# A decoder layer with experts: block results added to token rows by accumulating DMAs

**Profiler page.** How to read it: one execution, slowest core, us unless ns; L and a number is a source line. 1 busy time by engine, 2 the same in 40 slices (tenths; PEclk the granted TensorE clock), 3 DMA queues, 4 the chain that set the end, 5 groups by cost and what they waited for, 6 DMA issues and landing times. The chain is left out here.

```text
span 766.3 us, 12935 instructions
## 1 busy us (share of the span) xinstructions
PE 591.6 (77%) x3976; PEld 376.4 (49%) x3984; DVE 538.8 (70%) x881; ACT 438.5 (57%) x838; POOL 248.7 (32%) x268
## 2 busy tenths in 40 slices
PE   3458788887986978879867672848999999999730
PEld 1234454454544544545443331327888888887300
DVE  4626789588697796886977544856877877875476
ACT  3134665666667566666666534036777777786132
POOL 1041433333333343333333120024333233230673
PEclk9878999899999999999999986768999999999955
DMA  8001010010200200931003000345899999994575
GB/s 268 0 1 55 1 56 0 15 56 1 68 0 0 68 0 14 286 97 55 0 0 111 0 15 19 109 143 201 308 325 328 333 319 336 325 315 143 161 218 194
DMA packets 31836, 94.73 MB, mean 124 GB/s; under 512 B 4992, under 2 KB 5632, under 8 KB 28096
## 3 DMA queue, kind: packets, MB, share of 16 engines
q1 hardware_dynamic: 25920, 75.77, 29.3%
q0 software_dynamic: 5888, 18.62, 7.7%
HBM read 73.66 MB, written 20.71 MB: 123 GB/s over the span
## 5 line engine op out<-in xcount | busy, mean ns | idle before, releaser
L991 POOL TENSOR_TENSOR q_e<-q_e,qrec 128x512 f32<-128x512 f32 x64 | 66.8, 1043 | 144.5 <-DVE qrec L851 142.5
L1597 DVE SCALAR_TENSOR_TENSOR w_l<-gu_raw,w_h 128x1024 f16<-128x1024 f32 x52 | 61.4, 1222 | 44.9 <-ACT w_h L1380 44.0
L1683 POOL DMA_INDIRECT xg<-x_rows,at_x x52 | 51.2, 985 | 43.0 <-POOL at_x L1680 43.0
L464 PE MATMUL px<-ident,q_e 128*128 128x128 f32 x256 | 44.0, 298 | 23.1 <-POOL q_e L991 21.8
L625 ACT ACTIVATE k_e<-pk,kmx 128x512 f32<-128x512 f32 x64 | 44.0, 688 | 23.1 <-DVE kmx L832 22.4
L653 ACT ACTIVATE x_q<-px 128x512 f32<-128x512 f32 x64 | 37.9, 592 | 31.1 <-PE px L464 15.7
L464 PEld LDWEIGHTS px<-ident,q_e 128*128 128x128 f32 x256 | 31.1, 150 | 49.8 <-POOL q_e L991 32.9
L645 ACT ACTIVATE q_e<-q_e 128x512 f32<-128x512 f32 x64 | 40.4, 632 | 24.7 <-DVE q_e L841 24.7
L1380 ACT ACTIVATE w_h<-gu_raw 128x1024 f16<-128x1024 f32 x52 | 51.8, 1045 | 0.0
L985 POOL TENSOR_TENSOR prob<-prob,arec 128x1024 f32<-128x1024 f32 x16 | 32.5, 2036 | 58.8 <-DVE arec L810 58.8
L846 DVE TENSOR_REDUCE qsum<-q_e 128x8 f32<-128x512 f32 x64 | 43.3, 676 | 8.7 <-ACT q_e L645 8.6
(11 more groups left out here) (233 smaller groups left out, 1570.9 us busy)
## 6 DMA issues: line engine op xcount, KB each, us to landing
gu_raw<-wgu_dram SPq DMA_DIRECT2D x26, 1024.0 KB, 6.3
dn_raw<-wdn_dram SPq DMA_DIRECT2D x26, 512.0 KB, 7.7
y_rows<-ysb SPq DMA_DIRECT2D x52, 192.0 KB, 6.9
y_rows<-zero SPq DMA_DIRECT2D x1, 6144.0 KB, 28.5
xt_st<-xt_dram SPq DMA_DIRECT2D x8, 256.0 KB, 2.8
ctx_st<-ctx_dram SPq DMA_DIRECT2D x8, 256.0 KB, 3.9
x_st<-x_dram SPq DMA_DIRECT2D x8, 256.0 KB, 2.9
ctxt_st<-ctxt_dram SPq DMA_DIRECT2D x8, 256.0 KB, 2.7
```

The source lines that it names most:

```text
L464: mm = pe.transpose(px[:, 512 + 128 * t:640 + 128 * t], q_e[:, u % 2, 128 * t:128 * t + 128], ident[:])
L991: pool.tensor_tensor(q, q, qrec[:, u, :].unsqueeze(2).to_broadcast([128, XH, XD]), ALU.mult).then_inc(s_qnorm, 1)
L1597: dve.scalar_tensor_tensor(w_l[:, s, lo:hi], gu_raw[:, s, lo:hi], WS, w_h[:, s, lo:hi], ALU.mult, ALU.subtract).then_inc(s_gul, 1)
L1683: pool.indirect_dma_start(xg[0:LANES, q], None, x2_rows, bass.IndirectOffsetOnAxis(ap=at_x[0:LANES, q:q + 1], axis=0)).then_inc(s_ldx[q], 16)
```

**Starting point.**

| what | value |
|---|---|
| time, median of three | 767.88 us |
| profiled execution, its own time | 768.16 us |
| its span | 766.3 us |
| PE, DVE, ACT, POOL busy | 591.6, 538.8, 438.5, 248.7 us |
| first gate/up matmul of the block loop | at 519.4 us |
| last block result written from PSUM (L1391) | 709.4 us, 0.59 long |
| store of a block result (y_rows<-ysb), issue to landing, median | 6.9 us |
| gathers of results (L1706), POOL busy | 33.7 us in 32 |
| statistics of two tiles (L1667, 128x512) | 1.28 us |

**Computes.**

```python
x = layernorm(x + attn(x))
x = layernorm(x + xattn(x, ctx))
# _L0_ffn_ref, x: (1024, 512), E=16, TOPK=4, I=256
scores = sigmoid(x @ gate_w.T) + bias
topk_w, topk_idx = top_k(scores, TOPK)
topk_w = topk_w / (sum(topk_w, -1, keepdims=True) + 1e-20)
cw = sum(one_hot(topk_idx, E) * topk_w[..., None], axis=1)
g = einsum('th,eih->eti', x, Wg)
u = einsum('th,eih->eti', x, Wu)
z = silu(g) * u
zw = z * cw.T[:, :, None]
out = einsum('eti,ehi->th', zw, Wd)
out = out + silu(x @ Sg.T) * (x @ Su.T) @ Sd.T
x = layernorm(x + out)
```

**Change tried.** Two buffers of token rows in DRAM, one for each sub-tile, are zeroed instead of the unused part of y_rows. ScalarE's copy from PSUM scales each lane by the weight of its choice; these weights by lane and tile (share) are built by 32 more matmuls from two tables, the f16 part and the rest of wk. GpSimd adds each 96-row result to the rows of its tokens by an indirect DMA with compute_op=add; an add waits for the landing of the add to the same buffer in the block before. Vacant lanes get a row number past the tokens; token numbers begin at 1 for that. Behind the loop SyncE waits for all adds and loads the two buffers, and VectorE adds both to xres, tile by tile. The shared expert of tiles 4 and 5 moves ahead of the loop, while the first token rows are gathered.

```diff
-        y_rows = nc.dram_tensor("y_rows", (TILES * LANES, H), F32, kind="Internal").ap()
+        sum_rows = [nc.dram_tensor(f"sum_rows{a}", (B * S + 128, H), F32, kind="Internal").ap() for a in range(SUBS)]
...
 SyncE, in pair() and behind the loop
-                        if h == 0 and not first:
-                            for q in (SUBS, SUBS + 1):
-                                store(p - 1, q)
-                        if h == 1:
-                            for q in (0, 1):
-                                store(p, q)
...
+                for sent in s_sty:
+                    sp.wait_ge(sent, 16 * n)
+                for t in range(PAIRS):
+                    for a in range(SUBS):
+                        sp.dma_start(SUM[a][:, t], sum_rows[a][128 * t:128 * t + 128]).then_inc(s_yg[t], 16)
...
 TensorE, ahead of the loop
                 mm.then_inc(s_ids, 1)
+                pe.wait_ge(s_share_h, 1)
+                pe.wait_ge(s_share_l, 1)
+                for k in range(PAIRS * TOPK):
+                    mm = pe.matmul(pa[0:LANES, 512:512 + 2 * TILES], at_lane[:, k, :], at_share[:, k].rearrange("p i t -> p (i t)"),
+                                   start=(k == 0), stop=(k == PAIRS * TOPK - 1))
+                mm.then_inc(s_shp, 1)
+                shared(NEXT)
...
-                pe.wait_ge(s_acc, len(EARLY))
+                pe.wait_ge(s_acc, NEXT[-1] + 1)
+                pe.wait_ge(s_share, 3)
...
 ScalarE
+                    if i == 0:
+                        act.wait_ge(s_share_h, 1)
+                        act.wait_ge(s_share_l, 1)
                     act.activation(part, part, ACT.Copy, scale=token[:, i:i + 1]).then_inc(s_put_act, 1)
...
-                    act.activation(ysb[0:LANES, q], YB[q % 2][0:LANES], ACT.Copy, scale=1 / (WS * ZS)).then_inc(s_yo, 1)
+                    act.activation(ysb[0:LANES, q], YB[q % 2][0:LANES], ACT.Copy,
+                                   scale=share[0:LANES, bass.ds(2 * SUBS * p + q, 1)]).then_inc(s_yo, 1)
...
 VectorE, ahead of the loop, behind the lane tables
+                        dve.scalar_tensor_tensor(at_share[:, :, 1, :], at_tile[:], SHARE_LO,
+                                                 wk_d[:].unsqueeze(2).to_broadcast([128, n, TILES]), ALU.mult,
+                                                 ALU.mult).then_inc(s_share_l, 1)
...
 VectorE, behind the loop
-                            dve.scalar_tensor_tensor(xres[:, t, :], yg[:, m % 8], wk[:, t, k:k + 1], xres[:, t, :],
-                                                     ALU.mult, ALU.add).then_inc(s_add, 1)
...
+                def total3(t):
+                    dve.wait_ge(s_yg[t], 16 * SUBS)
+                    dve.wait_ge(s_acc, t + 1)
+                    for a in range(SUBS):
+                        if a == 1:
+                            dve.wait_ge(s_add, 2 * t + 1)
+                        dve.tensor_tensor(xres[:, t, :], SUM[a][:, t], xres[:, t, :], ALU.add).then_inc(s_add, 1)
+                    dve.wait_ge(s_add, 2 * t + 2)
+                    dve.bn_stats(st3[:, t, :], xres[:, t, :]).then_inc(s_stat3, 1)
...
 GpSimd
+                def add_y(b, h, sub, earlier):
+
+                    q = SUBS * h + sub
+                    t = SUBS * b + sub
+                    pool.tensor_copy(at_y[0:LANES, q:q + 1], ids[0:LANES, bass.ds(t, 1)]).then_inc(s_stage_y, 1)
+                    pool.wait_ge(s_stage_y, t + 1)
+                    pool.wait_ge(s_yo, t + 1)
+                    if due(earlier):
+                        pool.wait_ge(s_sty[SUBS * (1 - h) + sub], 16 * earlier)
+                    pool.sem_inc(s_passed, 1)
+                    pool.indirect_dma_start(sum_rows[sub], bass.IndirectOffsetOnAxis(ap=at_y[0:LANES, q:q + 1], axis=0),
+                                            ysb[0:LANES, q], None, compute_op=ALU.add).then_inc(s_sty[q], 16)
+
+                def pair(p, first, last):
+                    for h in range(2):
+                        if not last:
+                            pool.wait_ge(s_xt, 2 * SUBS * p + SUBS * h + SUBS)
+                            pool.sem_inc(s_passed, 1)
+                            for sub in range(SUBS):
+                                t = 2 * SUBS * p + SUBS * h + 2 * SUBS + sub
+                                load_x(t, SUBS * h + sub, t)
+                        if not (first and h == 0):
+                            for sub in range(SUBS):
+                                add_y(2 * p + h - 1, 1 - h, sub, p)
...
-                for m in range(PAIRS * TOPK):
-                    c = TOPK * (m // 8 * 2 + m % 2) + m % 8 // 2
-                    if m >= 8:
-                        pool.wait_ge(s_add, m - 7)
-                    pool.indirect_dma_start(yg[:, m % 8], None, y_rows,
-                                            bass.IndirectOffsetOnAxis(ap=slot_i[:, c:c + 1], axis=0)).then_inc(s_yg[m % 8], 16)
```

More of the change, by code:

```diff
@@ L43 @@
 LEAST = -(-B * S * TOPK // (2 * BLOCK))
-SEL_STEP, PAIRS_STEP, ROWS_STEP, TABLES_STEP = 9, 23, 27, 36
+SEL_STEP, PAIRS_STEP, ROWS_STEP, TABLES_STEP = 9, 26, 30, 39
 WEXP = 2 * I * HC + H * I // 128
@@ L48 @@
 ZS = 16.0
+SHARE_LO = 2048.0
 def due(count):
@@ L292, in _ @@
                     store_x2(j - 2)
-                sp.dma_start(y_rows[2 * BLOCK * LEAST:].rearrange("(t p) h -> p t h", p=LANES),
-                             zero[0:LANES].unsqueeze(1).to_broadcast([LANES, TILES - 2 * SUBS * LEAST, H])).then_inc(s_zero, 16)
+                for rows in sum_rows:
+                    sp.dma_start(rows.rearrange("(t p) h -> p t h", p=128),
+                                 zero[:].unsqueeze(1).to_broadcast([128, PAIRS + 1, H])).then_inc(s_zero, 16)
                 iteration(PAIRS - 2, 2)
@@ L302, in _ @@
                 store_x2(PAIRS - 1)
-                sp.wait_ge(s_zero, 16)
+                sp.wait_ge(s_zero, 16 * SUBS)
             @block.tensor
@@ L1119, in decoder_layer @@
         lane = sb("lane", [128, PAIRS, TOPK])
-        slot_i = sb("slot_i", [128, PAIRS * TOPK], U32)
+        beyond = sb("beyond", [128, 1])
+        vacant = sb("vacant", [128, TILES])
+        wk_h = sb("wk_h", [128, PAIRS * TOPK], F16)
+        wk_d = sb("wk_d", [128, PAIRS * TOPK])
+        at_share = sb("at_share", [128, PAIRS * TOPK, 2, TILES], F16)
+        share_p = sb("share_p", [128, TILES])
+        share = sb("share", [128, TILES])
         at_lane = sb("at_lane", [128, PAIRS * TOPK, LANES], F16)
@@ L1130, in decoder_layer @@
         at_x = sb("at_x", [128, 2 * SUBS], U32)
+        at_y = sb("at_y", [128, 2 * SUBS], U32)
         xg = sb("xg", [128, 2 * SUBS, H])
@@ L1142, in decoder_layer @@
             sem(n) for n in ("s_tab", "s_sco", "s_shh", "s_shl", "s_pos", "s_ids"))
+        s_wkh, s_share_h, s_share_l, s_shp, s_share = (
+            sem(n) for n in ("s_wkh", "s_share_h", "s_share_l", "s_shp", "s_share"))
+        s_xz, s_stage_y = sem("s_xz"), sem("s_stage_y")
         h_gu, h_sg, h_z, h_zt, h_zh, h_zl, h_y = (sem(n) for n in ("h_gu", "h_sg", "h_z", "h_zt", "h_zh", "h_zl", "h_y"))
@@ L1151, in decoder_layer @@
         s_yg = [sem(f"s_yg{i}") for i in range(8)]
-        EARLY, LATE = range(0, PAIRS // 2), range(PAIRS // 2, PAIRS)
-        LATE_SLOTS = ((4, 5, 6), (7,), (8,), (9,))
+        EARLY, NEXT, LATE = range(0, 4), range(4, 6), range(6, PAIRS)
         SHARED = [(1024 * c, 1024 * (c + 1)) for c in range(3)]
@@ L1162, in decoder_layer @@
         YB = [pf[:], pa[:, 1024:1536]]
+        SUM = [yg[:], gu_raw[:].rearrange("p s (t h) -> p (s t) h", h=H)]
         def pairs_of_blocks(eng):
@@ L1181, in load_dn, with pair @@
                     sp.dma_start(dn_raw[:, s], d["wdn"][bass.ds(e * 128, 128)]).then_inc(s_lddn[s], 16)
[L1183 to L1187, removed]
+                def pair(p, behind):
                     last = behind == 1
@@ L1210, in _ @@
                 load_gu(2, 0)
[L1211 to L1217, removed]
+                with sp.Fori(0, n - 2) as p:
+                    pair(p, 0)
+                pair(n - 2, 2)
+                pair(n - 1, 1)
+                for sent in s_sty:
[3 more added lines that the diff above has]
+                        sp.dma_start(SUM[a][:, t], sum_rows[a][128 * t:128 * t + 128]).then_inc(s_yg[t], 16)
                 for i in range(PAIRS):
@@ L1387, in split_x, with out @@
                                    XT[(SUBS * h + sub) % 2][:, 0:HC * LANES].rearrange("p (c t) -> p c t", c=HC), ACT.Copy).then_inc(s_gxh, 1)
-                def out(h, sub):
+                def out(p, h, sub):
                     q = SUBS * h + sub
-                    act.activation(ysb[0:LANES, q], YB[q % 2][0:LANES], ACT.Copy, scale=1 / (WS * ZS)).then_inc(s_yo, 1)
+                    act.activation(ysb[0:LANES, q], YB[q % 2][0:LANES], ACT.Copy,
+                                   scale=share[0:LANES, bass.ds(2 * SUBS * p + q, 1)]).then_inc(s_yo, 1)
                 def pair(p, first, second, last):
@@ L1426, in pair @@
```

(89 more changed lines are left out.)

**Effect.** The edit cost 7.8% of the run time.

The changed kernel takes 827.78 us, median of four runs (822.7 to 829.61), against 767.69 us (763.19 to 768.56, four runs) before: a ratio of 1.0781, 95% interval 1.0726 to 1.0836. The profiled executions took 822.7 us (span 820.8) and 768.16 us (span 766.3).

| stretch | before, us | after, us | difference |
|---|---|---|---|
| start of span to first group | 519.4 | 529.9 | +10.5 |
| first group to last group | 184.3 | 247.9 | +63.5 |
| last group to end of span | 62.6 | 43.0 | -19.6 |

A forecast was written before the change was run, and what follows sets the result against it. The prediction took GpSimd's four transfers and the waits between adds to bound the block loop at 8.3 us a block, above TensorE's 7.21. Sum: 768 + 25 (loop) + 8 (ahead) - 19 (behind) = 782 us, range 764 to 808.

The forecast's parts named there:

- the loop's: Block loop: 26 blocks x 1.1 us, less about 4 us of prefetch slack, adds 25 us.
- the other two terms: Outside the block loop: +8 us before it and -19 us after it.
- GpSimd's time per block: Block loop: four transfers at 2.0 us make 8.0 us on GpSimd, 8.3 taken, against TensorE's 7.21.
- What a small surplus becomes: Block loop: 1.1 us more in each of 26 blocks, less about 4 us, gives +25 us.
- The slack: Block loop: prefetched work absorbs about 4 us of the added block time.
- Adds that wait for adds: Block loop: each add waits until the previous block's add of the same half has landed, 8 to 9 us.
- DMA engines without room: Block loop: accumulation moves more bytes through DMA engines already 0.97 busy at 329 GB/s; no separate size given.
- Ahead of the loop: Before the first block: an extra VectorE pass (2.7 us), exposed ScalarE scalings (3.6), 32 matmuls, two shared-expert tiles; +8 us.
- Behind the loop: After the last block: 32 gathers and 32 weighted additions go, 56 us becomes 37, so -19 us.

**Why the prediction was wrong.**

The prediction was 782 us, with a range of 764 to 808; the kernel took 827.78. It had the direction and the place right, and one term of its sum, the loop's, too small by 38 us. Of the 46 us between forecast and measurement the other two terms make up 2, and 5 lie between the profiled execution, to which the stretches belong, and the median.

- **The main cause.** In the block loop GpSimd's own serial work sets the pace. With the two adds it takes 10.2 us a block, of which it runs for 6.57, spends 3.59 handing over between an index copy and its DMA, and truly waits for 0.05; TensorE needed 7.2 before. With the adds taken out and SyncE's stores put back the kernel took 750.9 us, and the time from the first to the last group of gate/up matmuls fell from 247.9 to 184.3 us, exactly as before the change. Two edits that take work off GpSimd helped: one index copy for two transfers, which leaves every transfer as it is, took the kernel to 806.2 us, and scatters without the add, which GpSimd issues faster, to 796.3 us.

- **The step that failed: GpSimd's time per block.** The prediction took four transfers of the kind seen before, 4 x 2.0 = 8.0 us, and 8.3 with waits. Two things were missing. An add isn't a gather: GpSimd needs 1.50 us to issue one, against 0.99 for a gather before, 1.08 beside the adds and 1.10 for a scatter without the add, so two adds are 1.0 us more (undisturbed, 1.43 each against 0.95). And GpSimd's instructions are stretched where they meet VectorE's weight splits (the instructions that form the second f16 part of the weights): undisturbed, two gathers (1.0 each), two adds (1.43) and what shows of four copies (0.19) are 5.6 us, but 6.57 were measured, so about 0.95 us a block. 8.16 (four times the measured 2.04) + 1.0 + 0.95 = 10.1, against 10.2 measured. In the timeline a copy that takes 0.19 us alone took 0.95 (its record of 1.42 less what overlaps the add before it) and ended together with a split of 1.22 us. The Trainium skill, "SBUF — State Buffer", section "Who interferes with whom", says that a VectorE instruction with two SBUF inputs contends with a GpSimd instruction that reads SBUF, and calls the ports that the two share an exclusive lock. By that rule the trace agrees: the split reads two SBUF tiles, the copy reads one, and they end within 0.02 us of each other, the copy having begun 0.3 us after the split. Nor is it one lucky pair. Of the 78 index copies between 545 and 745 us, 31 began while VectorE ran an instruction with two inputs in SBUF, and they took 0.20 to 1.21 us, 0.62 in the mean; the other 47 all took 0.19 or 0.20, also the 13 that began while VectorE ran one with an input in PSUM. No run took the splits away, so how much of the 10.2 us would go with them is still a reading of the timelines and not an experiment.

- **What a small surplus becomes.** The kernel has 26 blocks. At 8.3 us, 1.1 over TensorE's 7.2, the loop was to grow by 25 us after some slack; at 10.2, 3.0 over, it grew by 63.5. The slack was there as forecast: the first four blocks began 7.2 to 7.6 us apart, and only the fifth came late, by 4.6 us. From then on TensorE stood in front of the transposes waiting for gathered rows, 42.3 us in 22 recorded waits; the other 21 us of the 63.5 are TensorE's own matmuls, which took 204.1 us in place of 183.0 at a mean granted clock of 0.91 in place of 0.99. With the adds taken out both were as before again. The gathers were not slow (5.1 us to land, 7.1 before); they were issued late, behind the adds in GpSimd's order.

- **Adds that wait for adds.** The prediction named this chain too, at 8 to 9 us a block. It isn't what bound: an add lands in 6.6 us while GpSimd comes back to the same buffer only after 10.2. With buffers enough that no add waits for the block before, the kernel took 828.1 us, no less than with the wait.

- **DMA engines without room.** The prediction held that the adds move more bytes through engines that have no room. The profile counts no more: 87.13 MB in all with the adds, as much with SyncE's plain stores put back, and 94.73 before the change. It does count more time: the indirect DMAs took 11.5% of the engines' span with the adds and 7.4% as scatters without the add. But the engines, 0.97 busy before, had room: with the loop slowed by GpSimd they are at 0.77, and with a quarter of the adds' bytes they are at 0.62 in the middle of the loop while the kernel takes 820.8 us, hardly less than the 822.7 of the fastest run of the change. Here their high share beside a full TensorE was not a second bound.

- **Ahead of the loop: +8 us forecast, +10.5 found**, of which 1.0 was there already when the tile table was begun (497.2 us against 496.2; this moment alone differed by up to 5.6 us between the kernels that were run). The weights' table on VectorE now comes before ScalarE's eight scalings, VectorE's lane tables ahead of it took 4.45 us in place of 3.42 beside GpSimd's multiplication for the other weights' table (4.25 us, new too), then come 32 more matmuls, then two tiles of the shared expert, and the first transposes come at 527.7 us, right behind the shared expert's last matmul at 526.8. Timeline of the changed kernel ahead of the loop:

```profile
507.43 2.68 DVE L1609 SCALAR_TENSOR_TENSOR at_share<-at_tile,wk_d 128x2432 f16<-128x2432 f16 x1
...
510.22 3.62 ACT L1390 ACTIVATE at_tile<-at_tile,token 128x304 f16<-128x304 f16 x8 [8.69 <-DVE at_share L1609]
...
514.23 3.08 PE L1284 MATMUL pa<-at_share,at_lane 128*96 128x152 f16 x32
...
527.68 0.85 PE L1293 MATMUL pa<-ident,xg 96*128 96x96 f32 x8 [0.83 <-issue]
...
529.92 0.45 PEld L1302 LDWEIGHTS pk<-xg_h,w_h 128*128 128x128 f16 x4 [1.57 <-DVE xg_l L1638]
```

- **Behind the loop: -19 us forecast, -19.6 found.** Here the parts of the sum came out too, not only the total. From the last block result (784.3 us) to the first load pass 9.8 us (10 forecast), to the first addition 3.4 (3), the eight tiles take 18.7 (20), and the rest 4.6 (4). A tile takes 2.3 us on VectorE, two additions and the statistics, with no waits between tiles; 2.5 had been assumed. Timeline of the changed kernel behind the loop:

```profile
797.50 0.69 DVE L1684 TENSOR_TENSOR xres<-yg,xres 128x512 f32<-128x512 f32 x1 [2.75 <-DMA gu_raw<-sum_rows]
...
798.22 0.69 DVE L1684 TENSOR_TENSOR xres<-gu_raw,xres 128x512 f32<-128x512 f32 x1
...
798.95 0.69 DVE L1686 BATCH_NORM_STATS2 st<-xres 128x6 f32<-128x512 f32 x1
...
799.68 0.18 DVE L1688 BATCH_NORM_AGGREGATE mv<-st 128x2 f32<-128x6 f32 x1
799.78 0.67 DVE L1684 TENSOR_TENSOR xres<-yg,xres 128x512 f32<-128x512 f32 x1
```

What stays open: with one index copy for two transfers the loop still took 9.2 to 9.3 us a block where undisturbed GpSimd instructions and their gaps add up to some 7.8 (2.0 for two gathers, 2.9 for two adds, 0.4 for two copies, 2.5 for gaps). The rest lies in stretched instructions and in true waits of 0.3 to 0.5 us a block, and no run told these apart; nor is it settled whether four buffers gained anything there (802.0 us, 792.9 to 806.7, against 806.2, 799.6 to 809.2).

**What to carry to other kernels.**

Before work moves to an engine that looks idle, add up its serial time for one turn of the loop: every instruction, and the 0.9 us hand-over between a small copy and the DMA that reads it, against the time that the busiest engine needs. Price each kind of transfer by its own row: here an indirect add costs GpSimd half as much again as an indirect gather, and adds that are issued in front of gathers delay them. A saving behind a loop is paid once (19.6 us here), an excess in it with nearly every block (3.0 us each, 63.5 in all), so compare those two sums first. Leave room, too, for what runs beside the engine: here GpSimd's instructions grew by about 0.95 us a block, most visibly its copies beside VectorE's splits.

**What the runs showed of the hardware that was not expected.**

- An accumulating indirect DMA of 96 rows of 2 KB takes GpSimd 1.50 us to issue, and a quarter of the bytes changes nothing (1.55 us); the same scatter without the add takes 1.10. The queue of the indirect DMAs held 9,152 packets with the adds and 6,656 without, for the same 18.62 MB: 2,496 more, 48 for each of the 52 adds, and 11.5% of the DMA engines' span in place of 7.4%.
- Landing of an add was no slower than that of a store: 6.6 us, against 6.9 for the plain stores before, which ran beside busier DMA engines (0.97 against 0.77). The scatter without the add landed in 5.8 us.
- In the changed kernel's loop (545 to 745 us) an index copy on GpSimd that takes 0.19 us alone took 0.20 to 1.21 us where it began during a VectorE instruction with two inputs in SBUF (31 copies), and 0.19 or 0.20 in all other cases (47 copies).
- Two indirect DMAs whose indices are both ready follow each other 0.30 us apart on GpSimd; with an index copy between them it is 0.19 and then 0.85 to 0.95 us.
